# Two-layer graph network: shifted ones column in place of a dropped feature, and a four-deep ending of the last block

## What was changed

No feature is dropped any more. Each x1 row is shifted by 1/15 of its feature 128 (the shift is undone in the weights: FOLD and the fold products), so that column 128 can be overwritten by the ones column; GpSimd keeps the column's value (xones), writes the ones (fix), and puts the value back into the residual rows (own_rows). Rows of x1 have 512 values in place of 514. The weights are loaded whole, by five DMAs in place of seventeen, and TensorE makes the correction from them. The last block's four tiles have their own buffers; TensorE takes the A-side first and adds the bias to it by a product with a ones row, ScalarE scales it by the gate and does three of the four normalisations.

```diff
 # sync engine, first block of the second layer
-            kept = ((0, P, 0, 0), (0, P - 1, 1, DROPPED + 1), (P - 1, P, 1, DROPPED))
-            for p0, p1, c, d in kept:
-                sp.dma_start(Wsa_sb[p0:p1, c, 0:D], Wsa[d:d + p1 - p0, :]).then_inc(s_w3, 16)
-                sp.dma_start(Wg_sb[p0:p1, c, 0:D], Wg[d:d + p1 - p0, :]).then_inc(s_w3, 16)
-                for a, v in enumerate((Wa, Wb)):
-                    sp.dma_start(Wg_sb[p0:p1, c, D + a:D + a + 1],
-                                 v[0:1, d:d + p1 - p0].rearrange("o (p b) -> (o p) b", b=1),
-                                 allow_slow_non_contiguous=True).then_inc(s_w3, 16)
-            for a, W in enumerate((Wsa, Wg)):
-                sp.dma_start(Wrow[:, a, 0:D], on_all(W[DROPPED:DROPPED + 1, :])).then_inc(s_w3, 16)
+            sp.dma_start(Wsa_sb[:, :, 0:D], Wsa.rearrange("(c p) n -> p c n", p=P)).then_inc(s_w3, 16)
+            sp.dma_start(Wg_sb[:, :, 0:D], Wg.rearrange("(c p) n -> p c n", p=P)).then_inc(s_w3, 16)
             for a, v in enumerate((Wa, Wb)):
-                sp.dma_start(Wrow[:, 1, D + a:D + a + 1], on_all(v[:, DROPPED:DROPPED + 1])).then_inc(s_w3, 16)
+                sp.dma_start(Wg_sb[:, :, D + a:D + a + 1], v[0:1, 0:D].rearrange("o (c p) -> p c o", p=P),
+                             allow_slow_non_contiguous=True).then_inc(s_w3, 16)
             sp.dma_start(bgB[:, :], on_all(bg.rearrange("(o n) -> o n", o=1))).then_inc(s_w3, 16)
...
 # sync engine, store of x1
-                sp.wait_ge(s_x1, m + 1)
+                sp.wait_ge(s_fix, 2 * m + 2)
...
 # GpSimd, first layer (called for tile m - 4 ahead of the degrees of tile m)
+            def fix(m, i):
+                hi, lo = x1p[:, i, ONES:ONES + 1], x1p[:, i, D + ONES:D + ONES + 1]
+                pool.wait_ge(s_x1, m + 1)
+                past(pool)
+                pool.tensor_tensor(xones[:, bass.ds(tile_of(m), 1)], hi.bitcast(F32), lo.bitcast(F32), ALU.add)\
+                    .then_inc(s_fix, 1)
+                pool.wait_ge(s_fix, 2 * m + 1)
+                pool.tensor_tensor(x1p[:, i, :].rearrange("p (a n) -> p a n", n=D)[:, :, ONES],
+                                   consts[:, 3:5], consts[:, 3:5], ALU.mult).then_inc(s_fix, 1)
...
 # VectorE, first layer
-                dve.tensor_copy(x1p[:, i, 0:D], ui).then_inc(s_c0, 1)
+                dve.tensor_scalar(shift[:, i:i + 1], u[:, ONES:ONES + 1], SHIFT, None, ALU.mult).then_inc(s_shift, 1)
+                dve.wait_ge(s_shift, m + 1)
+                dve.tensor_scalar(x1p[:, i, 0:D], ui, shift[:, i:i + 1], None, ALU.add).then_inc(s_c0, 1)
...
 # TensorE, first block of the second layer
+                if k == 25:
+                    pe.wait_ge(s_w3, 16 * 5)
+                    pe.wait_ge(s_foldc, 2)
+                    for f, (whole, n) in enumerate(((Wsa_sb, D), (Wg_sb, DG))):
+                        for c in range(KC):
+                            ins = pe.matmul(fold_ps[f], fold[:, c, :], whole[:, c, 0:n], start=(c == 0),
+                                            stop=(c == KC - 1))
+                        ins.then_inc(s_fold, 1)
...
 # VectorE, first block
+                if k == 28:
+                    for f, (whole, n) in enumerate(((Wsa_sb, D), (Wg_sb, DG))):
+                        dve.wait_ge(s_fold, f + 1)
+                        for c in range(KC):
+                            dve.tensor_tensor(whole[:, c, 0:n], fold_ps[f], whole[:, c, 0:n], ALU.add)\
+                                .then_inc(s_wsum, 1)
...
 # TensorE, the last block's tiles
-            for t in range(TPB):
-                weights(NB - 1, (NB - 1) * TPB + t, t, qE_last, qA_last)
+            def part_A(t):
+                product3(qA_last[t], otA_hi, otA_lo, Wg_hi, Wg_lo, t, True)
+                pe.matmul(qA_last[t][:, 0:D], ones4[0:1, :], bgB[0:1, :], start=False, stop=True,
+                          skip_group_check=True).then_inc(s_qA4, 1)
+            def part_E(t):
+                product3(qE_last[t], otE_hi, otE_lo, Wsa_hi, Wsa_lo, t, False).then_inc(s_qE4, 1)
...
+            pe.wait_ge(s_ol, low + KC)
+            part_A(0)
+            part_A(1)
+            pe.wait_ge(s_ol, low + 2 * KC)
+            part_E(0)
+            part_E(1)
+            part_A(2)
+            part_E(2)
+            part_A(3)
+            part_E(3)
...
 # VectorE, the last block's tiles: in this order, in place of two pairs
+            def gated4(t):
+                dve.wait_ge(s_wA4, t + 1)
+                dve.wait_ge(s_ge4, t + 1)
+                dve.scalar_tensor_tensor(out=w4[:, t, :], in0=qE_last[t][:, 0:D], scalar=gr4[:, t, 0:1],
+                                         in1=w4[:, t, :], op0=ALU.mult, op1=ALU.add).then_inc(s_w4, 1)
+            def residual4(t):
+                dve.wait_ge(s_th4, t + 1)
+                dve.wait_ge(s_x4, t + 1)
+                dve.scalar_tensor_tensor(out=r4[:, t, :], in0=w4[:, t, :], scalar=0.5, in1=xe4[:, t, 0:D],
+                                         op0=ALU.mult, op1=ALU.add).then_inc(s_r4, 1)
+                dve.wait_ge(s_r4, t + 1)
+                dve.bn_stats(st4[:, t, :], r4[:, t, :]).then_inc(s_st4, 1)
+                dve.wait_ge(s_st4, t + 1)
+                dve.bn_aggr(mv4[:, t, :], st4[:, t, :]).then_inc(s_mv4, 1)
...
+            logits4(0)
+            logits4(1)
+            gates4(0)
+            gates4(1)
+            sums4(0)
+            gated4(0)
+            sums4(1)
+            gated4(1)
+            logits4(2)
+            residual4(0)
+            gates4(2)
+            residual4(1)
+            logits4(3)
+            sums4(2)
+            gated4(2)
+            gates4(3)
+            sums4(3)
+            residual4(2)
+            gated4(3)
+            residual4(3)
...
 # ScalarE, the last block's tiles
+            def scaled4(t):
+                act.wait_ge(s_gr4, t + 1)
+                act.activation(w4[:, t, :], qA_last[t][:, 0:D], ACT.Copy, scale=gr4[:, t, 1:2]).then_inc(s_wA4, 1)
+            def normed4(t):
+                act.wait_ge(s_r4, t + 1)
+                act.wait_ge(s_nm4, t + 1)
+                act.activation(w4[:, t, :], r4[:, t, :], ACT.Identity, bias=nm4[:, t, 1:2], scale=rs4[:, t:t + 1])\
+                    .then_inc(s_res4, 1)
```

More of the change, by code:

```diff
@@ L29 @@
 LOGITS, GATES, GATED, TANH, RESIDUAL, NORMED = 5, 6, 7, 8, 9, 11
+OWN = 7
 AHEAD = 4
-DROPPED = P
+ONES = P
+SHIFT = 1.0 / 15.0
+FOLD = -1.0 / 240.0
 TILE0 = 10
@@ L136, in two_layer_graph_kernel @@
         assert at <= a_raw
+        xe4, _, at = sb("xe4", [P, TPB, 2 * D], F32, at=a_slB)
+        ones4, _, at = sb("ones4", [P, P], F32, at=at)
+        w4, _, at = sb("w4", [P, TPB, D], F32, at=a_X)
+        r4, _, at = sb("r4", [P, TPB, D], F32, at=at)
+        lg4, _, at = sb("lg4", [P, TPB, 2], F32, at=at)
+        eg4, _, at = sb("eg4", [P, TPB, 2], F32, at=at)
+        gc4, _, at = sb("gc4", [P, TPB, 2], F32, at=at)
+        gr4, _, at = sb("gr4", [P, TPB, 2], F32, at=at)
+        st4, _, at = sb("st4", [P, TPB, 6], F32, at=at)
+        mv4, _, at = sb("mv4", [P, TPB, 2], F32, at=at)
+        vr4, _, at = sb("vr4", [P, TPB], F32, at=at)
+        rs4, _, at = sb("rs4", [P, TPB], F32, at=at)
+        nm4, _, at = sb("nm4", [P, TPB, 2], F32, at=at)
+        assert at <= a_X + unit_size
         place[0] = a_af0
@@ L147, in two_layer_graph_kernel @@
                                           for name in ("otA_hi", "otA_lo", "otE_hi", "otE_lo"))
-        Wrow, _, _ = sb("Wrow", [P, 2, DG], F32, at=a_af0)
+        fold, _, _ = sb("fold", [P, KC, P], F32, at=a_af0)
         Wsa_sb, Wsa_hi, Wsa_lo = parts("Wsa_sb", DG)
@@ L220, in two_layer_graph_kernel @@
         s_wd = sem("s_wd")
+        s_shift = sem("s_shift")
+        s_foldc = sem("s_foldc")
+        s_fold = sem("s_fold")
+        s_wsum = sem("s_wsum")
+        s_xf = sem("s_xf")
         s_den = sem("s_den")
@@ L232, in two_layer_graph_kernel @@
         s_xe = [sem(f"s_xe{i}") for i in range(2)]
+        s_xe4 = sem("s_xe4")
+        s_xl4 = sem("s_xl4")
+        s_x4 = sem("s_x4")
+        s_one4 = sem("s_one4")
+        s_qA4 = sem("s_qA4")
+        s_qE4 = sem("s_qE4")
+        s_lg4 = sem("s_lg4")
+        s_eg4 = sem("s_eg4")
+        s_gc4 = sem("s_gc4")
+        s_gr4 = sem("s_gr4")
+        s_gd4 = sem("s_gd4")
+        s_ge4 = sem("s_ge4")
+        s_wA4 = sem("s_wA4")
+        s_w4 = sem("s_w4")
+        s_th4 = sem("s_th4")
+        s_r4 = sem("s_r4")
+        s_st4 = sem("s_st4")
+        s_mv4 = sem("s_mv4")
+        s_vr4 = sem("s_vr4")
+        s_rs4 = sem("s_rs4")
+        s_nv4 = sem("s_nv4")
+        s_nm4 = sem("s_nm4")
+        s_res4 = sem("s_res4")
+        s_res4b = sem("s_res4b")
+        s_out4 = sem("s_out4")
         s_out = [sem(f"s_out{i}") for i in range(2)]
@@ L450, in _ @@
             res_out(last - 1, TPB - 1)
+            sp.wait_ge(s_step, NT * (NB - 1))
             for t in range(TPB):
-                xe_in(last + t, t)
```

(149 more changed lines are left out.)

53 lines of the change are left out of this document (29 added, 24 removed).

## What the kernel has to compute

```python
deg = max((adj != 0).sum(-1), 1)
pooled = rsqrt(deg) * (adj + I) * rsqrt(deg) @ x + x
x1 = layernorm(x + relu(pooled @ W0 + b0))          # first layer
h = x1 @ W_sa
e = where(adj != 0, exp(-leaky_relu(s_left[:, None] + s_right[None, :], 0.01)), 0)
x_a = e / (e.sum(1) + 1e-5) @ h
x_b = adj @ (x1 @ W_g) + b_g
g_a = sigmoid([adj @ x1, x1] @ Wa.T + ba); g_b = sigmoid([adj @ x1, x1] @ Wb.T + bb)
out = layernorm(x1 + sigmoid(g_a * x_a + g_b * x_b))  # second layer
```

## The kernel as it stood

| what | value |
|---|---|
| time, median of 3 | 998.19 us (997.22 to 998.33) |
| the profiled execution: its time, its span | 998.3 us, 996.5 us |
| busy share PE, DVE, ACT, POOL | 95%, 71%, 68%, 46% |
| chain that ended last | PE 89%, SPq 4%, DMA 2%, DVE 2%, ACT 1% |
| PE idle ahead of L1171, waiting for xs | 7.6 us, one wait |
| issues of weight loads over 128 partitions (L406, L407, L409, first round) | 0.38, 0.42, 0.53 and 0.43 us |

### Its profile

One profiled execution on the slowest core, in us unless ns is written; L12 is line 12 of the kernel. 1 busy time (PEld: TensorE's weight loads), 2 busy tenths in 40 slices (PEclk: granted clock), 3 DMA queues, 4 the chain that ended last, 5 costly groups with the idle time before them and its releaser, 6 DMA issues.

```text
span 996.5 us, 17510 instructions
## 1 busy us (share of the span) xinstructions
PE 948.8 (95%) x4426; PEld 777.1 (78%) x4426; DVE 702.8 (71%) x1470; ACT 679.2 (68%) x1266; POOL 454.9 (46%) x564
## 2 busy tenths in 40 slices
PE   4989999999999996999999999999999999999993
PEld 3778888888888865788788788888878878878882
DVE  5498888888888842477577657657747757765766
ACT  6767666666664865767867867777776686786751
POOL 1233223322332645555555555645555555555551
PEclk9999999999999998999999999999999999999997
DMA  9999989898863325444362424333333434242421
GB/s 333 329 339 328 358 277 266 278 276 268 272 209 132 105 108 192 177 140 149 112 228 101 159 95 146 102 137 122 106 137 100 148 111 143 100 159 95 146 77 43
DMA packets 54624, 176.94 MB, mean 178 GB/s; under 512 B 6682, under 2 KB 21050, under 8 KB 45754
## 3 DMA queue, kind: packets, MB, share of 16 engines
q1 hardware_dynamic: 54586, 176.53, 53.0%
HBM read 159.68 MB, written 16.83 MB: 177 GB/s over the span
## 4 chain that ended last, share of the span: by engine, by line
PE 89%; SPq 4%; DMA 2%; DVE 2%; ACT 1%; issue 1%; POOL 0%; POOLq 0%; ACTq 0%; DVEq 0%
PE bank L1081 22%; PE bank L1182 12%; PE bank L1183 12%; PE bank L1186 11%; PE bank L1172 11%; PE bank L1171 11%; PE bank L1200 5%; PE bank L1070 2%; DMA raw<-in_adj_dram 1%; PE bank L1097 1%; SPq L409 1%; SPq L303 1%; DMA xs<-x_parts 1%; PE bank L1089 1%; PE bank L1100 1%
## 5 line engine op out<-in xcount | busy, mean ns | idle before, releaser
L511 POOL TENSOR_TENSOR elo<-em,ehi 128x512 fp32r<-128x512 f32 x256 | 339.9, 1328 | 279.4 <-ACT ehi L657 278.8
L886 DVE SCALAR_TENSOR_TENSOR em<-bank,qsr,af 128x512 f32<-128x512 f32 x256 | 191.1, 749 | 202.0 <-ACT bank L648 196.0
L1081 PE MATMUL bank<-X,af 128*128 128x512 f32 x1024 | 252.7, 400 | 5.8 <-DVE X L738 5.3
L644 ACT ACTIVATE af<-adjw 128x512 fp32r (+1 forms) x256 | 161.3, 630 | 109.2 <-PE bank L1172 106.2
L1081 PEld LDWEIGHTS bank<-X,af 128*128 128x128 f32 x1024 | 189.9, 191 | 44.6 <-issue 6.3
L1171 PE MATMUL bank<-af,xs 128*128 128x512 f32 x512 | 202.7, 396 | 7.6 <-DMA xs<-x_parts 7.6
L1182 PE MATMUL bank<-ehi,xs 128*128 128x512 f32 x512 | 204.5, 399 | 3.3 <-DVE otE_lo L895 1.8
L1172 PE MATMUL bank<-af,xs 128*128 128x512 f32 x512 | 202.7, 396 | 0.0
L1183 PE MATMUL bank<-ehi,xs 128*128 128x512 f32 x512 | 201.9, 394 | 0.0
L648 ACT ACTIVATE bank<-slB,nsr 128x512 f32 (+1 forms) x256 | 172.9, 675 | 6.7 <-DVE em L886 6.7
L1186 PE MATMUL bank<-elo,xs 128*128 128x512 f32 x512 | 160.9, 395 | 0.4 <-POOL elo L511 0.4
(11 more groups left out here) (98 smaller groups left out, 979.6 us busy)
## 6 DMA issues: line engine op xcount, KB each, us to landing
xs<-x_parts SPq DMA_DIRECT2D x64, 1028.0 KB, 5.0
raw<-in_adj_dram SPq DMA_DIRECT2D x128, 512.0 KB, 5.0
x_parts<-x1p SPq DMA_DIRECT2D x32, 257.0 KB, 5.3
xe<-x_parts SPq DMA_DIRECT2D x32, 257.0 KB, 4.1
X_in<-in_x_dram SPq DMA_DIRECT2D x8, 512.0 KB, 8.7
xres<-in_x_dram SPq DMA_DIRECT2D x32, 128.0 KB, 3.7
adj_spill<-adjw SPq DMA_DIRECT2D x2, 2048.0 KB, 7.9
adjw<-adj_spill SPq DMA_DIRECT2D x2, 2048.0 KB, 9.7
```

The source lines that it names most:

```text
L511: pool.tensor_tensor(elo[:, k % EH_SLOTS, :], em[:, k % EM_SLOTS, :], ehi[:, k % EH_SLOTS, :].bitcast(F32), ALU.subtract).then_inc(s_elo, 1)
L644: act.activation(af[:, k % AF_SLOTS, :], chunk, ACT.Copy, bias=-ZERO).then_inc(s_af, 1)
L886: dve.scalar_tensor_tensor(out=em[:, k % EM_SLOTS, :], in0=e1x[0 if first else k % 2][:, :], scalar=qsr[:, col:col + 1], in1=af[:, k % AF_ ...
L1081: ins = pe.matmul(bank[i][:, :], af0[:, unit, j * P:(j + 1) * P], X[:, unit * JU + j, :], start=(unit == 0 and j == 0), stop=(unit == UNIT ...
```

## A guess before measuring

The prediction took TensorE to bound the kernel almost throughout, at 89% of the chain of waits. Its terms summed as 998.2 - 9 (stall) + 2 (fold products) - 7 (tail) + 0.5, about 985 us, range 980 to 991.

## Timing with the edit

New time over old: 0.9726, so faster.

The changed kernel took 970.6 us (median of 4 runs, 970.41 to 970.89) against 998.21 us, a ratio of 0.9726 with a 95% interval of 0.9709 to 0.9743. The gain is 27.6 us; 13 were forecast, and the time lies outside the range of 980 to 991 us.

What follows compares the result with a forecast made beforehand.

Steps and rivals of the forecast that it cites:

- two places: Where TensorE leaves its bound: the stall in the second layer's first block, about 9 us, and the tail, 7 us.
- The stall in the first block: Second layer's first block: uneven weight loads hold the sync queue, xs comes late; with five loads about 9 us vanish.
- The fold products: Second layer's first block: four added full-f32 products at 0.42 us each give back about 2 us.
- The first layer: VectorE gains a tiny operation per tile, GpSimd two; TensorE stays the bound, nothing counted to 1 us.
- The stall on the x1 buffers: Way to be slower: x1 store waits for GpSimd, VectorE stalls half a microsecond per tile, 1001 us; slower: chance 0.03.
- The ending: Last block's four tiles: four-deep buffers, A-side first, bias in TensorE, work on ScalarE; end at about 987, 7 us gained.
- a cheaper tile on VectorE: Ending: a tile costs VectorE about 2 us instead of 3.5, as the 0.87 us bias pair goes.
- second pair: Ending: last two of four tiles, through two buffers, 986.08 to near 994.1, 8 us on VectorE alone.

## Looking back

### Why the prediction was wrong in size

**The main cause.** The prediction said that the kernel is bound by TensorE almost throughout, that it "leaves that bound in two places, and the change acts on both". So it looked for gains only where TensorE waited, and put the spacing of the second layer's products at no change, without a reason. That step failed. Where one engine is the bound, the spacing of its instructions is the term to size, and the change moved it: folding the ones column into the row made a row 512 values instead of 514, so that every x1 operand, the stationary one, starts at a multiple of 256 bytes from the moving operand. The step of ten 128x512 products fell from 2.328 to 2.271 us, and blocks two to eight from 567.2 to 554.5 us, 12.7 us of the 27.6. Moving the x1 tile by 32 bytes against the moving operands in the changed kernel gives it back: the step rises to 2.334 us and the time from 0.9722 to 0.9866 of the kernel before, 14 us. Moving that tile by 256 bytes (0.9710), or all tiles together by 32 (0.9725), changes nothing. The row's length stood in the description of the change; the prediction has no term for it.

**The stall in the first block: mechanism and size right.** The forecast was that loads over 127 partitions hold the sync engine's queue and that about 9 us vanish with them. With the weights over 128 partitions as the only edit, the kernel before took 0.9900 of its time (0.9884 to 0.9917), 10 us less; 9.2 us of that lie in the first block, where the stall was. The two issues of 5.40 and 5.66 us became 0.43 each and TensorE's window from 380 to 390 us was filled. While the 127-partition loads ran, from 362 to 373 us, the window of the kernel before reads

```profile
362.00:373.00 11.00, 9.14 (x37) 6.13 (x36) 4.69 (x9) 8.49 (x18) 5.10 (x4) 1.00 0.07 23
```

a DMA share of 0.07, about one of sixteen engines. The Trainium skill ("DMA: Bandwidth & Descriptors", in the section on why a DMA increments its semaphore by 16 and not by 1) states that 127 partitions put everything on one engine; the trace agrees with its 0.07.

**The fold products: right, by luck in the price.** Two us were forecast, four products at 0.42 us; 1.73 us stand on the chain of waits, 0.43 each. The forecast took 0.42 us for a spacing. In the only row ahead of it that has this number, it is the duration of one fp32r product of 258 columns at the lower clock, and the next one started 0.21 us behind it. The fold products are full f32 and ran at full clock, each recorded as two that start 0.22 us apart.

**The first layer: right as far as can be seen.** Nothing to one microsecond was forecast; the second layer's first product starts at 318.23 us instead of 317.54, 0.7 later. That start scatters by about 2 us between runs whose first layer is the one of before (317.54 to 319.57). The stall on the x1 buffers, named as the way to a slower kernel, did not come.

**The ending: size right, part of it for a reason that was not forecast.** Seven us were forecast, from a cheaper tile on VectorE and no second pair; the traces show 24.2 against 17.0 us behind the last copy of the accumulators. With the old ending put back the changed kernel took 0.9786 instead of 0.9722 of the time of before, 6 us more. The second pair, 8 us on VectorE alone, is gone, and VectorE's busy time behind the copies fell from 13.2 to 9.0 us; what each part of the new ending (the order, the bias in TensorE, the work moved to ScalarE) gives was not tried singly.

About 1.3 of the 7.2 us (an estimate, 24.2 - 22.9) have to do with TensorE's clock, which the forecast of the ending leaves out. These are windows (length, busy us and instructions of PE, PEld, DVE, ACT and POOL, granted clock, DMA share, GB/s) from the middle of TensorE's work for the four tiles, in the kernel before, in the kernel before with its weights over 128 partitions, and in the changed kernel:

```profile
975.00:978.50 3.50, 3.50 (x19) 3.50 (x19) 0.43 (x5) 0.22 (x2) 0.00 (x0) 0.51 0.00 0
```

```profile
968.00:971.40 3.40, 3.40 (x30) 3.40 (x30) 1.65 (x12) 0.41 (x2) 0.00 (x0) 1.00 0.00 0
```

```profile
955.00:958.00 3.00, 3.00 (x22) 2.53 (x22) 2.59 (x13) 1.73 (x5) 2.30 (x3) 1.00 0.01 3
```

In the first the granted clock was 0.51, the lower of its two levels; the products started 0.215 us apart instead of 0.12, and VectorE stood idle 2.36 us until the second tile's were done. In the second the same ending ran at full clock, VectorE waited 1.23 us there, and the ending took 22.9 us instead of 24.2. TensorE had stood idle for 1.76 us ahead of its first product there in both, so why the clock fell in one alone stays open; in the changed kernel it was idle 0.34 us and kept the full clock up to its last product. The changed kernel with the old ending shows the fall too (0.53 for 3.5 us), so its 6 us hold this part.

Whether TensorE leads the new ending is not settled. Its products, with bias products of 0.62 us, stand on the chain of waits for 6 of the 17 us; two shorter products in place of each bias product left the time the same within the noise (0.9724 against 0.9722, either good to 0.0014).

**The sum.** -7.9 up to the end of the first block, -12.7 in the steady blocks and -7.2 in the ending make the 27.8 us between the two spans. The first of these holds about 1.8 us of the faster products too (32 steps, an estimate). Without the middle term the prediction's 985 us would have been close: 998.2 - 7.9 - 7.2 is 983.

### What to carry to other kernels

Where TensorE is the bound, compare the distance between the starts of its products, not only its idle time: a layout change that looks like DMA housekeeping moved it here by 2.4% over more than two thousand products. For fp32r products of 512 columns, as here, keep rows of stationary operands a multiple of 256 bytes long, and start their tile at a multiple of 256 bytes from that of the moving operand; an extra column is then better folded into the row than appended. The products of 258 columns showed no such gain (0.120 us apart with their tiles placed and not), and other types were not tried. A DMA that fills one partition fewer than 128 can hold a queue for 5 us, and it is the load behind it that pays.

### What the runs showed of the hardware that was not expected

- The place of the stationary operand against the moving one sets the spacing of fp32r products of 128x512, at the same granted clock. With the two starts a multiple of 256 bytes apart, ten took 2.27 us; with 8 bytes off, 2.334; 32, 2.334; 64, 2.317; 96, 2.327; 128, 2.324; 192, 2.335. At 16 bytes they took 2.278, which fits no simple rule. (64, 96, 128 and 192 come from rows read one behind another at different offsets, and hold some of each other's cost.) The Trainium skill ("TensorE: Matmul & The Clock Gate", "Step-by-step: what each phase is for") states that loading the next weights takes no SBUF read bandwidth from the running matmul. No run here measures that bandwidth: a weight load lasted 188 ns in both kernels, and yet the place of what it loads cost 6 ns in 227 per product.
- A badly placed operand leaves a trail: after one row in four was read 8 bytes off, the next row's step took 2.287 us although its own reads were well placed.
- The first layer's 128x512 products, whose tiles are a multiple of 256 bytes apart in both kernels, follow at the good spacing in both: in the rows below, before and after, 17 products begin within 4.02 - 0.39 us and 20 within 4.70 - 0.39 (0.39 us is the last one's duration), 227 ns apart.

```profile
204.13 4.02 PE L1081 MATMUL bank<-X,af 128*128 128x512 f32 x17
```

```profile
204.05 4.70 PE L1263 MATMUL bank<-X,af 128*128 128x512 f32 x20
```

- What in the chip makes the place count stays open. Moving the moving operands alone was not tried, since their tiles fill their region.
- With the same ending, TensorE's granted clock fell to 0.51 for 3.4 us in one run and not in another, and that ending took 24.2 and 22.9 us.
